# A decoder layer on one core: the steps ahead of the first expert matmul written out in an order of their own

### Which function is being tuned?

```python
# 1. attention: 16 heads of 8, an ALiBi bias by key position
scores = einsum('bqhd,bkhd->bhqk', q, k) / sqrt(8)
attn = softmax(scores + bias[None, :, None, :])
x = layernorm(x + einsum('bld,ed->ble', out, Wo) + bo)
# 2. eight experts, all computed, 128 -> 256 -> 128, weighed by a gate
h = relu(einsum('edi,bsi->bsed', proj_in, x))
o = einsum('eid,bsed->bsei', proj_out, h)
gate = einsum('bks,bkse->bse', weights, one_hot(ensembles, 8))
x = layernorm(x + einsum('bsei,bse->bsi', o, gate))
# 3. one of 8 linear layers, the same for all tokens
idx = argmax(log_softmax(logits) - log(-log(u)))
x = layernorm(x + einsum('btd,de->bte', x, W[idx]) + b[idx])
```

### What does the change do?

The slot tables now hold from step 0 on. What steps -3 to -1 did is written out as one function `ramp` on each engine. New helpers (`keys`, `asks`, `values`, `max_turned`, `project_out`, `turn_gate`, `high_max`, `out_turned`, `x1_high`, `low_max`, `x_sum`, `x1_low`, `add_bias`, `write_q`, `read_q`, `write_k`, `read_k`, `load_gate`, `load_xt`, `send_max`) hold lines that stood in the steps before, with the PSUM bank or the block as an argument. In the ramp the projections use four banks (`ps_pf`, `ps_moe` and the two of `ps_hid`) where they used `ps_pf` alone, the raw `w_out` has space of its own (in `hid` and `ln_x`), and two ScalarE instructions of four elements stand ahead of the first use of Identity and Exp. The selection of `ffw` and `ffb` was 16 instructions of 128x128; it is now two multiplies of 128x1024 in the ramp and two sums in slots 4 and 6 of step 0. What waits for `ffw` and `ffb` does so in step 1, and the first expert matmul of step 0 stands ahead of the transposition of block 1's maxima instead of behind it.

```diff
-SETUP_B = 5
-SETUP_END = 30
+SETUP_BIAS, SETUP_MAX, SETUP_IN, SETUP_OUT, SETUP_END = 1, 3, 12, 14, 18
...
-    for t in range(-3, NB + 1):
-        run(Step(t, t // 2, t % 2))
+    for t in range(first, NB + 1):
+        run(at(t))
...
+        w_out_raw = [hid[:].rearrange("p h (c d) -> p (h c) d", d=D), ln_x[:, 1:3, :, :].rearrange("p n j d -> p (n j) d")]
+        w_raws = [w_raw[:, 0, :, :], w_raw[:, 1, :, :]] + w_out_raw
```

On SyncE:

```diff
             sp.dma_start(xt[:, 0, :], x_t[0]).then_inc(ld_xt[0], 16)
+            sp.dma_start(rest[:], rest_c).then_inc(s_rest, 16)
+            sp.dma_start(rows[:], rows_c.broadcast_to([P, ROWSLEN])).then_inc(s_rows, 16)
             sp.dma_start(gw[:, 0, :, :], gate_w[0]).then_inc(ld_gate[0], 16)
...
+            def ramp():
+                write_k(0, 0)
+                write_q(0, 0)
+                sp.wait_ge(s_zero, 1)
+                sp.wait_ge(k_out, 32)
+                heads_k(0, 0)
+                read_q(0, 0)
+                for n in range(2):
+                    load_w(n, w_in)
+                read_k(0, 0)
+                sp.wait_ge(s_zero, 2)
+                heads_q(0, 0)
+                load_gate(1, 1)
+                for n in range(2, 4):
+                    load_w(n, w_out)
+                sp.dma_start(xtok[:, 0, :, :], x_tok[0]).then_inc(ld_xtok[0], 16)
+                send_max(0)
+                write_k(1, 1)
+                write_q(1, 1)
+                load_xt(2, 0)
+                read_k(1, 1)
+                read_q(1, 1)
+                heads_k(1, 1)
+                spread_gates(at(-1))
+                sp.dma_start(xtok[:, 1, :, :], x_tok[1]).then_inc(ld_xtok[1], 16)
+                load_gate(2, 0)
+                heads_q(1, 1)
+                sp.dma_start(ff_all[:, :, 0:D], ffn_w).then_inc(s_ffw, 16)
+                sp.dma_start(ff_all[:, :, D:2 * D], ffn_b.broadcast_to([P, NOPS, D])).then_inc(s_ffw, 16)
+                stack_k(2, 0)
+                stack_q(2, 0)
```

On GpSimd:

```diff
+            def ramp():
+                for s in (at(-2), at(-1)):
...
+                    for e in range(PICKP):
+                        pick_expert(s, e)
+                    if s.attend:
...
+                        add_bias(0, 0)
+                    for n in range(5):
+                        sum_gates(s, n)
+                    last_sum(s)
+                rstd(0, 0)
```

On ScalarE:

```diff
+            nc.scalar.activation(gate_rows[:, 0:NT], minus_half[0:E, :], ACT.Identity)
             act.wait_ge(s_first, 16)
...
+            def ramp():
+                s, before = at(-1), at(-2)
+                high(ps_pf, kh, bks, pe_k, k_out, 0, kh_done)
+                high(ps_moe, qh, bqs, pe_q, q_out, 0, qh_done)
+                keep_vals(before)
+                high(ps_hid[0], kh, bks, pe_k, k_out, 1, kh_done)
+                high(ps_hid[1], qh, bqs, pe_q, q_out, 1, qh_done)
+                setup_logs()
+                nc.scalar.activation(gate_rows[:, 0:NT], minus_half[0:E, :], ACT.Exp)
+                high_max(0)
+                high_parts(win_h, 0)
+                high_parts(win_h, 1)
+                high_parts(wout_h, 2)
+                exps(s, 0)
+                exps(s, 1)
+                keep_rows(s, ps_moe)
+                exps(s, 2)
+                exps(s, 3)
+                high_parts(wout_h, 3)
+                for j in range(4, 8):
+                    exps(s, j)
+                out_turned(0)
+                keep_vals(s)
+                high(ps_hid[0], kh, bks, pe_k, k_out, 2, kh_done)
+                scale_out(0, 0, x1[:, 0, :, :])
+                x1_high(0, 0)
+                high(ps_hid[1], qh, bqs, pe_q, q_out, 2, qh_done)
```

On VectorE:

```diff
-            def setup_ffn():
+            def choose_ffn():
+
                 dve.wait_ge(s_ffw, 32)
-                for n in range(NOPS):
-                    for dst, src in ((ffw, ffw_all), (ffb, ffb_all)):
-                        if n == 0:
-                            did(nc.vector.tensor_scalar(dst[:], src[:, 0, :], choice[:, 10, 0:1], None, ALU.mult))
-                        else:
-                            did(nc.vector.scalar_tensor_tensor(out=dst[:], in0=src[:, n, :], scalar=choice[:, 10, n:n + 1],
-                                                               in1=dst[:], op0=ALU.mult, op1=ALU.add))
+                for n in range(2):
+                    part = ff_all[:, 4 * n:4 * n + 4, :]
+                    did(nc.vector.tensor_tensor(part, part, choice[:, 10, 4 * n:4 * n + 4].unsqueeze(2).broadcast_to([P, 4, 2 * D]), ALU.mult))
+
+            def sum_ffn(n):
+                did(nc.vector.tensor_reduce(ffwb[:, n, :], ff_all[:, :, D * n:D * (n + 1)].rearrange("p o x -> p x o"),
+                                            AX.X, ALU.add))
...
-                    if s.fixed == -1 and c in (5, 7, 9):
-                        (setup_more if c == 5 else setup_choice if c == 7 else setup_ffn)()
+                    if s.fixed == 0 and c in (4, 6):
+                        sum_ffn(c // 2 - 2)
...
+            def ramp():
+                s = at(-1)
+                low(ps_pf, kl, kh, bks, kh_done, 0, kl_done)
+                low(ps_moe, ql, qh, bqs, qh_done, 0, ql_done)
+                nc.vector.memset(q_heads[0:ROWS, :, :, :], 0.0).then_inc(s_zero, 1)
+                low(ps_hid[0], kl, kh, bks, kh_done, 1, kl_done)
+                low(ps_hid[1], ql, qh, bqs, qh_done, 1, ql_done)
+                for n in range(PICKV):
+                    pick_expert(at(-2), PICKP + n)
...
+                bias()
+                choose_first()
+                for j in range(8):
+                    maximum(0, j)
+                low_max(0)
+                choose_last()
+                for n in range(PICKV):
+                    pick_expert(at(-1), PICKP + n)
+                for n in range(2):
+                    low_parts(win_l, win_h, n)
+                for n in range(2, 4):
+                    low_parts(wout_l, wout_h, n)
+                normalise(s, 0)
+                normalise(s, 1)
+                for j in range(2):
+                    maximum(1, j)
+                x_sum(0, 0)
+                stats(0, 0)
...
+                variance(0, 0)
+                for j in range(2, 6):
+                    maximum(1, j)
+                low(ps_hid[0], kl, kh, bks, kh_done, 2, kl_done)
+                choose_ffn()
+                x1_low(0, 0)
+                for j in range(6, 8):
+                    maximum(1, j)
+                low(ps_hid[1], ql, qh, bqs, qh_done, 2, ql_done)
```

On TensorE:

```diff
+            def start(s):
+                if s.fixed == 0:
+                    pe.wait_ge(s_set, SETUP_IN)
+                    pe.wait_ge(kl_done, 3)
+                    pe.wait_ge(ql_done, 3)
+                hidden(s, 0)
...
+            def ramp():
+                s = at(-1)
+                keys(0, 0, ps_pf)
+                asks(0, 0, ps_moe)
...
+                pe.wait_ge(kl_done, 1)
+                values(0)
+                keys(1, 1, ps_hid[0])
+                asks(1, 1, ps_hid[1])
+                for j in range(8):
+                    score(0, 0, j)
...
+                max_turned()
+                logit(s, 0)
+                logit(s, 1)
+                pe.wait_ge(gate_done, 1)
+                turn_gate(ps_moe)
+                logit(s, 2)
+                logit(s, 3)
+                pe.wait_ge(s_set, SETUP_BIAS)
+                weigh(s, 0)
+                logit(s, 4)
+                logit(s, 5)
+                weigh(s, 1)
+                logit(s, 6)
+                logit(s, 7)
+                weigh(s, 2)
+                weigh(s, 3)
+                score(1, 1, 0)
+                score(1, 1, 1)
+                pe.wait_ge(otok_done, 2)
+                tiles_t(ps_at, lambda j: o_tok[:, j, :], pe_ot)
+                project_out(0)
+                values(1)
+                pe.wait_ge(kl_done, 2)
+                keys(2, 0, ps_hid[0])
+                for j in range(2, 6):
+                    score(1, 1, j)
+                pe.wait_ge(ln_out[0], 1)
+                tiles_t(ps_at, lambda j: x1[:, 0, j, :], pe_x1t)
+                pe.wait_ge(ql_done, 2)
+                asks(2, 0, ps_hid[1])
+                score(1, 1, 6)
+                score(1, 1, 7)
```

More of the change, by code:

```diff
@@ L122, in __init__, with at, pipeline @@
         self.fb, self.fu, self.fh = t - 1, 1 - u, i - 1 + u
-def pipeline(eng, run, after_first=None, after_second=None):
-    for t in range(-3, NB + 1):
-        run(Step(t, t // 2, t % 2))
[L131 to L134, removed]
+def at(t):
+    return Step(t, t // 2, t % 2)
+def pipeline(run, first=0):
+    for t in range(first, NB + 1):
+        run(at(t))
 def due(count):
@@ L166, in decoder_layer @@
         wout_l = sb("wout_l", [P, NC * D], F32R)
-        ffw = sb("ffw", [P, D])
-        ffb = sb("ffb", [P, D])
+        ffwb = sb("ffwb", [P, 2, D])
+        ffw, ffb = ffwb[:, 0, :], ffwb[:, 1, :]
         xt = sb("xt", [P, 2, BLK])
@@ L294, in _, with load_w, load_gate, load_xt @@
```

(117 more changed lines are left out.)

165 lines of the change are left out of this document (74 added, 91 removed).

### What did one profiled run look like?

One profiled execution on the slowest core, in us unless ns is written; L12 is line 12 of the kernel. 1 busy time (PEld: TensorE's weight loads), 2 busy tenths in 40 slices (PEclk: granted clock), 3 DMA queues, 4 the chain that ended last, 5 costly groups with the idle time before them and its releaser, 6 DMA issues.

```text
span 739.9 us, 15220 instructions
## 1 busy us (share of the span) xinstructions
PE 671.4 (91%) x5442; PEld 487.7 (66%) x5442; DVE 545.6 (74%) x1249; ACT 395.5 (53%) x748; POOL 520.9 (70%) x616
## 2 busy tenths in 40 slices
PE   3583899999999999999999999999999999999982
PEld 1161567767677777777676767777777767667651
DVE  5438579696978787786869787877868596867662
ACT  2141454657473747556564737475565647374642
POOL 7106457788787878787887878787878878765552
PEclk9997699999999999999999999999999999999995
DMA  5863442625334344435253444444352523302000
GB/s 149 225 175 135 138 151 87 202 85 182 101 117 165 124 158 123 159 103 200 86 196 92 131 145 124 159 135 146 111 194 88 202 79 95 115 18 115 14 6 24
DMA packets 57706, 93.49 MB, mean 126 GB/s; under 512 B 5400, under 2 KB 45208, under 8 KB 55576
## 3 DMA queue, kind: packets, MB, share of 16 engines
q1 hardware_dynamic: 57632, 92.53, 38.6%
HBM read 74.95 MB, written 17.04 MB: 124 GB/s over the span
## 4 chain that ended last, share of the span: by engine, by line
PE 60%; DVE 21%; issue 6%; POOL 5%; ACT 4%; DMA 3%; SPq 1%; DVEq 0%; ACTq 0%; POOLq 0%
PE ps_at L925 7%; PE ps_hid L852 6%; PE ps_moe L863 6%; PE ps_moe L866 6%; PE ps_hid L854 5%; PE ps_hid L853 5%; PE ps_moe L864 5%; DVE hid L772 4%; PE ps_score L908 4%; DVE smax L705 3%; PE ps_score L888 3%; DVE hid_l L752 3%; DVE o_tok L722 3%; POOL hid_l L460 2%; PE ps_pf L974 2%
## 5 line engine op out<-in xcount | busy, mean ns | idle before, releaser
L580 ACT ACTIVATE hid_h<-hid 128x512 fp32r<-128x512 f32 x256 | 159.6, 629 | 226.4 <-DVE hid L772 223.0
L460 POOL TENSOR_TENSOR hid_l<-hid,hid_h 128x512 fp32r<-128x512 f32 x128 | 164.5, 1285 | 125.8 <-ACT hid_h L580 115.1
L772 DVE SCALAR_TENSOR_TENSOR hid<-ps_hid,gates 128x512 f32<-128x512 f32 x256 | 176.0, 687 | 67.5 <-POOL hid_l L460 42.3
L852 PE MATMUL ps_hid<-x1h,win_h 128*128 128x512 f32 x256 | 110.8, 433 | 3.0 <-DVE hid L772 2.1
L863 PE MATMUL ps_moe<-hid_h,wout_h 128*128 128x512 f32 x256 | 112.7, 440 | 0.0
L866 PE MATMUL ps_moe<-hid_l,wout_h 128*128 128x512 f32 x256 | 103.5, 404 | 3.0 <-POOL hid_l L460 1.7
L854 PE MATMUL ps_hid<-x1l,win_h 128*128 128x512 f32 x256 | 101.4, 396 | 0.0
L853 PE MATMUL ps_hid<-x1h,win_l 128*128 128x512 f32 x256 | 101.2, 395 | 0.0
L864 PE MATMUL ps_moe<-hid_h,wout_l 128*128 128x512 f32 x256 | 100.4, 392 | 0.0
L752 DVE TENSOR_TENSOR hid_l<-hid,hid_h 128x512 fp32r<-128x512 f32 x128 | 93.2, 728 | 3.4 <-PE ps_moe L866 2.0
L705 DVE TENSOR_REDUCE smax<-ps_score 128x8 f32<-128x512 f32 x128 | 84.2, 680 | 12.1 <-PE ps_score L888 11.5
(11 more groups left out here) (95 smaller groups left out, 1034.1 us busy)
## 6 DMA issues: line engine op xcount, KB each, us to landing
gates<-gate_dram SPq DMA_DIRECT2D x16, 2048.0 KB, 7.6
k_stack<-k_dram SPq DMA_DIRECT2D x16, 384.0 KB, 3.6
k_heads<-k_dram SPq DMA_DIRECT2D x64, 96.0 KB
q_stack<-q_dram SPq DMA_DIRECT2D x16, 384.0 KB, 3.4
q_heads<-q_dram SPq DMA_DIRECT2D x64, 96.0 KB
xt<-in_x_t SPq DMA_DIRECT2D x16, 256.0 KB, 3.5
k_dram<-k_parts SPq DMA_DIRECT2D x16, 256.0 KB, 2.0
q_dram<-q_parts SPq DMA_DIRECT2D x16, 256.0 KB, 2.0
```

The costliest lines, as they stand in the source:

```text
L460: nc.gpsimd.tensor_tensor(hid_l[:, c % HB, :], hid[:, c % HB, :], hid_h[:, c % HP, :].bitcast(F32), ALU.subtract).then_inc(low_odd, 1)
L580: nc.scalar.activation(hid_h[:, c % HP, :], hid[:, c % HB, :], ACT.Copy).then_inc(high_done, 1)
L772: nc.vector.scalar_tensor_tensor(out=hid[:, c % HB, :], in0=ps_hid[c % 2][:], scalar=0.0, in1=gates[:, s.eu, c // 2, :], op0=ALU.max, op1= ...
L852: nc.tensor.matmul(ps_hid[c % 2][:], win_h[:, w], x1h[:, s.eu, :], start=True, stop=False)
```

### How long did it take before?

| what | value |
|---|---|
| time, median of 3 runs | 741.63 us (740.94 to 741.91) |
| the profiled execution's own time | 741.79 us |
| its span | 739.9 us |
| TensorE busy (share of the span) | 671.4 us (91%) |
| VectorE busy | 545.6 us (74%) |
| GpSimd busy | 520.9 us (70%) |
| ScalarE busy | 395.5 us (53%) |
| mean granted TensorE clock | 0.973 of full |
| first of the 256 `ps_hid` matmuls of L852 | 83.16 us |

### Did it help?

Faster: a run takes 2.5% less time than it did.

| | before | changed |
|---|---|---|
| time, median | 741.49 us (740.94 to 741.91, 4 runs) | 723.7 us (717.82 to 724.29, 4 runs) |
| ratio | | 0.9746, 95% interval 0.9702 to 0.979 |
| span of the profiled execution | 739.9 us | 716.0 us |
| first expert matmul | 83.16 us | 59.93 us |
| from there to the end of the span | 656.7 us | 656.1 us |

The kernel became 17.8 us faster by the medians.

What follows compares the result with a forecast made beforehand. Ahead of the first expert matmul a chain of waits bounds the kernel, no engine full. About 11 plus 15 us leave, some 5 return, step 0 gives back 2: 741.6 - 21 + 2, about 722.5 us, range 714 to 731.

Steps and rivals of the forecast that it cites:

- What bounds the kernel ahead of the first expert matmul: Before the first expert matmul at 83.16 us: a chain of waits, no engine full; everything from step 0 on unchanged.
- The maxima of block 0 land some 11 us earlier: Ramp: q_stack reloaded near 19.5 and block 0's maxima uninterrupted, so they land near 32 instead of 42.78 us.
- Choice and selection free 15 us: Ramp, VectorE held from about 58.5 to 73.5: choice moves into idle time, selection becomes two multiplies and two sums.
- two pieces: Ramp: about 11 us from block 0's earlier maxima, then 15 us from choice and FFN selection, both leaving the path.
- the first piece: Ramp: block 0's maxima landing earlier, about 11 us off the path.
- Some 5 us return: Ramp: some 5 us come back through blocks 1 and 2's values and keys, the selecting multiplies and block 2's queries.
- Step 0 gives back about 2: Step 0 loses about 2 us of the gain.
- the two reasons given: Step 0, about 2 us: its maxima queue on the DMA behind block 2's late query trip; VectorE has two more sums.
- Denser matmuls may keep the clock up and return 1 or 2 us: TensorE, at half clock from 70 to 80 us before: denser matmuls may avoid that and return 1 or 2 us.
- Slower, because bulk loads delay the maxima: Ramp queue: bulk loads stretch stores and reloads, experts start no earlier, step 0 awaits sums; about 745 us, chance 0.02 slower.

Runs made afterwards that it cites:

- the first profile: The changed kernel with no further edit, its profiled execution in the main measurement: 717.82 us, where the median of 4 runs was 723.7 us.
- the second: The changed kernel run again with no edit, for another profile: 722.73 us.

### Why was the prediction right?

The main cause is that the experts start 22 to 23 us earlier and the rest of the kernel stays the same. The first expert matmul moved from 83.16 to 59.93 us in one profile of the changed kernel and to 60.9 in another; from there to the end the kernel before took 656.7 us, the changed one 656.1 and 660.0. That is a median of 723.7 us instead of 741.49. The way to the first expert matmul got shorter in two stretches and longer in one: up to the first logits (the attention scores of block 0 behind its maxima) by 13.2 us, from there to the sum ahead of block 0's layer norm by 13.8 (31.96 to 18.20), and from the sum to the first expert matmul it grew by 3.7.

*What bounds the kernel ahead of the first expert matmul.* The forecast read the first 83 us as a chain of waits with no engine full, and everything behind as fixed work. Both held: three parts of the change, each undone by itself, moved the first expert matmul by 3.7 to 7.5 us, and the part behind took 654.4 to 660.0 us in all eight profiles.

*The maxima of block 0 land some 11 us earlier.* They did so by 13.2 us (logits from 42.83 to 29.62). The forecast put the landing near 32 and that of the reloaded queries (`q_stack`) near 19.5; the scores that wait for them started at 16.73 and 17.22. Two causes of this piece were isolated. With the old order of transfers put back alone, keys read back ahead of the query store, the store took 4.36 us instead of 2.0, the first scores came at 21.58 instead of 17.22 and the first expert matmul 3.7 us later. With block 1's projections put back between the maxima and the split of `w_in` behind them, the maxima were transposed at 31.88 instead of 24.56, the first expert matmul came 7.5 us later, at 68.4, and the time rose to 728.84 us. These two moves together are the largest part that was measured: an order on the engines in which nothing stands between block 0's maxima and their way to the queue.

*Choice and selection free 15 us.* VectorE did have those 15.1 us off the path to the layer norm, but as the worth of the part that is too much. With both left out of the kernel before, they gave 8.7 us at the first expert matmul and 10.1 us of time (741.37 to 731.28), because GpSimd, still building block 1's gate, held the norm's reciprocal root until 68.8. With the last part of the choice and the 16 instructions put back into the new order, they cost 4.4 us, since they took 7.7 us there and not 15.1 (the logarithms had been taken before, and the multiplies no longer stretched) and replaced two multiplies of 2.6. The forecast added two pieces as if each kept its size without the other. The stretch they stood in, from the first logits to the sum, shrank by 13.8 us all the same. With both left out of the kernel before it shrank by 11.2 (from 31.96 to 20.80), and in the new order GpSimd has that gate done at 44.3, ahead of the norm, so that nothing is given back there. The other 2.6 us were not isolated; in the old order the projection of block 2's keys (2.08 us of TensorE, at 58.44) stood ahead of the transposition of block 0's attention output, in the new one it stands behind it. That the sum of the forecast came out is in part luck: the first piece was 2.2 us larger than forecast, the second 1.2 smaller, and 1.3 us less returned.

*Some 5 us return.* From the sum ahead of the layer norm to the first expert matmul the kernel before took 8.4 us, the changed one 12.1: 3.7 returned. In that stretch of the chain stand the two selecting multiplies (2.6 us on VectorE) and the wait for block 2's queries (2.06 us at its end).

*Step 0 gives back about 2.* Of the two reasons given, the sums were right and the queue was not. TensorE waited 0.8 us for the maxima of block 1 in the first profile and not at all in the second. But a sum of 2.00 us stands between two gatings on VectorE, TensorE paused 1.84 us behind it, and the granted clock was then 0.57 from 80 to 88 us; step 0 took 41.87 us in that execution and 38.14 in the kernel before, 3.7 us more. With the sums left out alone TensorE didn't pause there and the clock stayed at 1.00, step 0 took 38.0 us, the rest from the first expert matmul on 656.8 and the kernel 719.77. In the profile that took 717.82 us the pause was 1.2 us, the clock didn't fall and step 0 took 39.1 us, 1.0 more than before. So the forecast of 2 lies between the two cases. The other executions, 723.26 to 724.29 us, fit a fall like that, since their mean clocks, 0.953 to 0.956, are that of the profile with the fall (0.956) and not that of the one without (0.960); no timeline of them is on record. Why the times with the old order of transfers spread from 722.39 to 730.11 us stays open.

*Denser matmuls may keep the clock up and return 1 or 2 us.* They didn't. The granted clock was 0.50 from 20 to 50 us and fell back at the start of step 0, and its recorded mean went from 0.973 down to 0.96.

*Slower, because bulk loads delay the maxima.* They didn't: from the transposition of the maxima to the first logits it took 5.5 us in the first profile (24.13 to 29.62) and 6.0 in the second, and 5.35 before (37.48 to 42.83).

The three parts put back one by one come to 15.6 us (3.7 + 4.4 + 7.5) of 22.3, each read from one profile, where the start of the experts varies by up to 2 us. The other 7 weren't isolated: block 0's own query projection, which no longer waits for a bank (with the old order of transfers the scores still start 2.0 us earlier than before), GpSimd's earlier gate, the table loads moved into idle time, and what the parts share.

### What carries over to other kernels?

Where a pipeline is written by one slot table, look at its first steps apart: no engine is full there, and the table makes them wait for each other in an order that only suits the steady state. Read the worth of a part from the wait that stands behind it, not from the part's own length: 15.1 us of VectorE were worth 8.7 in the old order, and the 7.7 us that the same work took in the new one were worth 4.4. And what is moved out of a slack stretch must not land on the engine that feeds TensorE in a full one: two sums of 2 us each made step 0 1.0 us longer where TensorE only paused behind one of them, and 3 to 4 us longer where the clock fell to half behind that pause.

### What did the runs show of the hardware?

A short pause of TensorE can be followed by half clock while TensorE is full again. At the same place of step 0, behind one of VectorE's two sums, TensorE paused 1.84, 1.33 and 1.20 us in three profiles, and the granted clock was then 0.57 over 8 us; in a fourth it paused 1.19 us, and the clock stayed at 1.00. (The last three had one more pause, of 0.54 us, some 2.5 us later.) So the length of the pause alone didn't decide it, and what did isn't shown. Two kernels without these sums had neither pause nor fall. The Trainium skill ("TensorE: Matmul & The Clock Gate", Part 1, the clock gate) gives TensorE two clock levels, 1.2 and 2.4 GHz; the trace agrees, with stretches at 0.50 and 1.00 and mixtures only where a stretch holds both.

The granted clock in the records is not to be trusted at the start of a trace. The kernel before shows 1.00 in every stretch up to 60 us, but its timeline of TensorE has

```profile
51.76 3.63 PE L925 MATMUL ps_at<-vals,probs 128*64 128x18 f32 x64 [0.91 <-DVE o_tok L722]
...
94.14 1.06 PE L925 MATMUL ps_at<-vals,probs 128*64 128x18 f32 x32
```

which is 57 ns for each matmul there and 33 later, at a clock recorded as 1.00 both times. In the changed kernel 64 of the same matmuls took 3.61 us at a recorded 0.50. So the kernel before ran these at the lower rate too, and the fall of the mean clock from 0.973 before to 0.96 after says less than it seems to.

A small VectorE instruction can take ten times as long. In the changed kernel one of 8 elements for each partition stands at the head of the maxima:

```profile
16.40 2.06 DVE L737 TENSOR_SCALAR choice<-rows,pick 128x8 f32<-128x8 f32 x1
...
26.41 0.21 DVE L741 TENSOR_SCALAR choice<-choice,pick 128x8 f32<-128x8 f32 x1
```

The first ran beside GpSimd's sums (16.11 to 21.48) and ended at 18.46, as the first of these sums did (18.43); the second ran beside none of them. With block 1's projections put back between the maxima the sums began later, at 20.04, and the first instruction took 0.24 us, at 14.78. The Trainium skill ("SBUF — State Buffer", Who interferes with whom) has GpSimd and VectorE take turns on one pair of ports, for a whole instruction, when VectorE works in certain modes, and names this instruction among those that can; the trace agrees, 2.06 us against 0.21 and 0.24. The `ffb` multiply of 2.37 us in the kernel before, at 64.69, stands beside GpSimd's sums too, which began at 64.66.
